# Cross-attention and mixture-of-experts kernel: two sorted groups instead of one, and expert tiles among the jobs of the last batch

**Profile.** The page is one execution under the profiler, slowest core; times in us unless marked ns, Lnnn a source line. Parts: engine busy times, 40 slices in busy tenths (PEclk is TensorE's granted clock), DMA queues, the critical chain, the costliest instruction groups (busy, mean ns, idle before and its releaser), DMA issues. The chain is left out here.

```text
span 192.3 us, 4497 instructions
## 1 busy us (share of the span) xinstructions
PE 173.9 (90%) x1524; PEld 120.3 (63%) x1524; DVE 113.1 (59%) x404; ACT 80.8 (42%) x176; POOL 87.6 (46%) x124
## 2 busy tenths in 40 slices
PE   7879888999999999999999996976929999999993
PEld 2556665776866866877877773745716447766650
DVE  0394955357788788648548579175386464443343
ACT  2254356666646647647546656622000013322300
POOL 7446161500940941941901268884022004777780
PEclk9999999999999999999999999995555799999999
DMA  5999999999999999999998023441102676789700
GB/s 146 232 351 330 305 403 401 393 379 376 400 386 406 349 402 403 400 397 396 404 396 336 30 110 113 161 171 65 44 0 110 166 219 194 175 250 318 243 5 27
DMA packets 20839, 49.97 MB, mean 260 GB/s; under 512 B 3111, under 2 KB 8079, under 8 KB 20817
## 3 DMA queue, kind: packets, MB, share of 16 engines
q1 hardware_dynamic: 17840, 43.48, 64.4%
q0 software_dynamic: 2128, 5.53, 7.6%
q10 hardware_dynamic: 850, 0.68, 1.3%
HBM read 12.31 MB, written 38.28 MB: 263 GB/s over the span
## 5 line engine op out<-in xcount | busy, mean ns | idle before, releaser
L524 ACT ACTIVATE probs<-s_ps 77x512 f32<-77x512 f32 x64 | 32.7, 590 | 19.8 <-PE s_ps L933 19.7
L624 DVE TENSOR_REDUCE smax<-bank 128x4 f32<-128x308 f32 x64 | 26.1, 470 | 16.4 <-PE bank L910 16.4
L410 POOL DMA_INDIRECT out_dram<-ys,xs x21 | 20.7, 986 | 20.9 <-DVE ys L761 16.3
L339 POOL TENSOR_TENSOR rstd<-mv,minus_half 128x2 f32<-128x2 f32 x8 | 5.8, 719 | 47.3 <-DVE mv L595 47.3
L929 PE MATMUL s_ps<-qT,kz 32*77 32x256 f32 x256 | 23.5, 390 | 0.6 <-ACT nmaxT L495 0.6
L532 ACT COPY xsT<-s_ps 128x256 f32<-128x256 f32 x21 | 7.7, 372 | 27.6 <-PE s_ps L1057 27.6
L394 POOL DMA_INDIRECT sorted_x<-xrow,row x14 | 13.9, 996 | 11.6 <-DMA sorted_x<-zeros 4.8
L949 PE MATMUL bank<-probs,vaug 77*32 77x256 f32 x256 | 17.1, 385 | 0.0
L979 PE MATMUL bank<-xnT,wq_sb 128*128 128x256 f32 x64 | 15.4, 384 | 1.9 <-ACT xnT L473 1.0
L1066 PE MATMUL bank<-we_sb,xsT 128*128 x56 | 15.4, 397 | 0.3 <-ACT xsT L532 0.3
L910 PE MATMUL bank<-kz,qT 32*128 32x154 f32 x256 | 15.1, 300 | 0.0
(11 more groups left out here) (136 smaller groups left out, 330.2 us busy)
## 6 DMA issues: line engine op xcount, KB each, us to landing
sorted_x<-zeros SPq DMA_DIRECT2D x15, 2056.0 KB, 26.7
xs<-sorted_x SPq DMA_DIRECT2D x21, 257.0 KB, 3.3
x_sb<-in_x_dram SPq DMA_DIRECT2D x8, 256.0 KB, 8.0
we_sb<-in_L_ffn_expert_w_dram SPq DMA_DIRECT2D x8, 256.0 KB, 5.1
we_last<-in_L_ffn_expert_w_dram SPq DMA_DIRECT2D x8, 128.0 KB, 5.2
ctx_sb<-in_ctx_dram ACTq DMA_DIRECT2D x2, 231.0 KB
out_dram<-ys,xs POOLq DMA_INDIRECT x21, 3.5
wq_sb<-in_L_xattn_Wq_dram SPq DMA_DIRECT2D x1, 256.0 KB, 5.2
```

Source lines behind the costliest of these rows:

```text
L410: g.indirect_dma_start(out_rows[:, :], bass.IndirectOffsetOnAxis(ap=xs[n % RING][:, TOKEN:TOKEN + 1].bitcast(U32), axis=0), ys[n % RING][: ...
L524: a.activation(probs[:, n % U].rearrange("p r s -> p (r s)"), s_ps[r][0:SK, :], ACT.Exp).then_inc(S["exp"], 1)
L624: v.tensor_reduce(smax[:, i, 4 * r:4 * r + 4], bank_of["mx", b, k][:, 0:4 * SK].rearrange("p (h k) -> p h k", k=SK), AX_X, ALU.max).then_i ...
```

**Old kernel.**

- time, median of 3 (lowest to highest): 195.17 us (193.84 to 195.38)
- profiled execution: 194.02 us, its span 192.3 us
- TensorE matmuls (PE) busy: 173.9 us, 90%
- VectorE (DVE) busy: 113.1 us, 59%
- ScalarE (ACT) busy: 80.8 us, 42%
- GpSimd (POOL) busy: 87.6 us, 46%
- mean granted TensorE clock: 0.946 of full speed

**Task.**

```
x   = x + xattn(layernorm(x), ctx)          # x (8, 256, 256), ctx (8, 77, 192), 16 heads of 16, float32
h   = layernorm(x)                          # 2048 tokens of 256
p   = softmax(h @ router_w + router_b)      # 8 experts
idx, gate = argmax(p), max(p)
out = x + gate * (h @ expert_w[idx] + expert_b[idx])
```

**Patch.** The sorted tokens form two groups, batches zero to three and four to six, each with its own array and list of tiles: 15 slots for the first (8 + 7) and 13 for the second (6 + 7). Within a group two experts share a region, one growing up from its start and one growing down from its end, so that the arrays have 5376 and 4352 rows in place of 15360. The lists take 13 counted steps on VectorE in place of 8 (the code of the list itself, the fills and the constants is cut below). The ring has eight slots in place of ten. Batches zero to four are scattered one in each of the steps two to six, batches five and six in the tail. Batch five's transpose for the router and its routing, and the output projection of batch six, move from step seven into the tail; there tiles zero to three stand singly between the jobs of batches five to seven, tiles four to seven behind the last `rank`, then four dense jobs, the other twenty tiles and four dense jobs. VectorE runs the tail in a written order of its own.

```diff
@@ -38,7 +38,7 @@
 
 
 
-    GROUPS = (range(0, B - 1),)
+    GROUPS = (range(0, 4), range(4, B - 1))
     NG = len(GROUPS)
     group_of = {b: g for g in range(NG) for b in GROUPS[g]}
     CAP = [len(g) * SQ for g in GROUPS]
...
+    ZT = 2
+
+    NOBODY = [NE // 2 * n for n in REGION]
+    FT = [6 if n // P % 3 == 1 else 2 for n in NOBODY]
+    FILLS = [(n // P + ZT) // ft for n, ft in zip(NOBODY, FT)]
+    RING = 8
...
-    SCATTERS = {5: (0, 1), 6: (2, 3, 4), 7: (5,)}
+    SCATTERS = {b + 2: (b,) for b in range(B - 3)}
...
 
             m, f, k = step + MAXI, step + FRONT, step + BACK
             if step == L:
-                plan = [("pv", k, 1), ("S", L, 0), ("S", L, 1), ("oT", k, 0), ("oT", k, 1), ("x2T", k - 1, 0),
-                        ("S", L, 2), ("aT", k, 0), ("S", L, 3), ("lg", k - 1, 0), ("wo", k, 0), ("pv", L, 0),
-                        ("pv", L, 1), ("rank", k - 1, 0)]
+                plan = [("pv", k, 1), ("S", L, 0), ("S", L, 1), ("oT", k, 0), ("oT", k, 1), ("S", L, 2), ("S", L, 3),
+                        ("pv", L, 0), ("aT", k, 0), ("pv", L, 1)]
...
 
-        TAIL = [("oT", L, 0), ("oT", L, 1), ("x2T", E, 0), ("aT", L, 0), ("lg", E, 0), ("wo", L, 0), ("rank", E, 0),
-                ("x2T", L, 0), ("lg", L, 0), *dense(0, 5), *tiles(0, ST), *dense(5, U)]
+        TAIL = [("x2T", E - 1, 0), ("oT", L, 0), ("oT", L, 1), ("wo", E, 0), ("aT", L, 0), *tiles(0, 1), ("wo", L, 0),
+                ("lg", E - 1, 0), *tiles(1, 2), ("x2T", E, 0), *tiles(2, 3), ("x2T", L, 0), ("lg", E, 0),
+                ("lg", L, 0), ("rank", E - 1, 0), *tiles(3, 4), ("rank", E, 0), *tiles(4, 8), *dense(0, 4),
+                *tiles(8, ST), *dense(4, U)]
 
...
                                     ALU.add).then_inc(S["xbias"], 1)
                 if valid(k) and k < E:
                     norm2(k)
-                elif k == E:
-                    spread2(k)
                 if step >= 0 and valid(f + 2):
                     norm1(f + 2)
...
                     take_x2T(n)
                 elif kind == "aT":
                     take_aT(n)
-                elif kind == "rank" or (kind == "lg" and n not in group_of):
-                    exp_logits(n)
+                elif kind == "lg" and n == L:
+                    for b in range(E - 1, B):
...
                 v.tensor_tensor(ohg[:, t0:t1], cand[:, t0:t1], idx[:, t0:t1].unsqueeze(2).broadcast_to([P, T, NE]),
                                 ALU.is_equal).then_inc(rt, 1)
+                if b in group_of:
+                    dve.wait_ge(rt, 6)
+                    v.tensor_tensor(oh[:, b, 0:T], ohg[:, t0:t1], sign[:].unsqueeze(1).broadcast_to([P, T, NE]),
+                                    ALU.mult).then_inc(S["oh"], 1)
 
             def gates(b):
...
                 if valid(f + 2):
                     first_moments(f + 2)
+                if step == L:
+                    continue
...
                     neg_max(m)
-                if valid(k - 1) and step < L:
+                if valid(k - 1):
                     ranked(k - 1)
                 if valid(k):
                     residual(k)
                 if valid(k - 1):
-                    if step == L:
-                        ranked(k - 1)
-                        norm2(k)
                     gates(k - 1)
                     rows(k - 1)
                 for g in range(NG):
...
 
+            divide(L)
+            residual(E)
+            take_y(0)
+            residual(L)
+            take_y(1)
+            norm2(E)
+            take_y(2)
+            norm2(L)
+            for b in range(E - 1, B):
+                route(b)
+            take_y(3)
+            for b in range(E - 1, L):
+                ranked(b)
+                gates(b)
+                rows(b)
+            gates(L)
+            shares(L)
             for kind, n, i in TAIL:
-                if kind == "oT" and i == T - 1:
-                    divide(n)
-                elif kind == "lg":
-                    route(n)
-                    if n not in group_of:
-                        gates(n)
-                        shares(n)
-                elif kind == "rank":
-                    ranked(n)
-                    if n == E:
-                        norm2(L)
-                    gates(n)
-                    rows(n)
-                    if n == GROUPS[-1][-1]:
+                if kind == "dense":
+                    take_dense(n)
+                elif kind == "tile" and n > 3:
+                    take_y(n)
+                    if n == 5:
                         tile_list(NG - 1)
-                elif kind == "wo":
-                    residual(n)
-                elif kind == "dense":
-                    take_dense(n)
-                elif kind == "tile":
-                    take_y(n)
```

More of the change, by code:

```diff
@@ L48, in xattn_moe_kernel @@
     ST = sum(SLOTS)
-    ZT, FT = 2, 8
-    FILLS = [(NE * cap // P + NE) // FT for cap in CAP]
-    RING = 10
+    REGION = [cap + 2 * P for cap in CAP]
+    ZT = 2
[3 more added lines that the diff above has]
+    RING = 8
     X2, GATE, TOKEN, ROW = DM, 2 * DM, 2 * DM + 1, 2 * DM + 2
@@ L63, in xattn_moe_kernel @@
     out_rows = out.rearrange("b s d -> (b s) d")
-    sorted_x = [nc.dram_tensor(f"sorted_x{g}", (NE * CAP[g] + NE * P, ROW), F32, kind="Internal").ap()
+    sorted_x = [nc.dram_tensor(f"sorted_x{g}", (NOBODY[g] + ZT * P, ROW), F32, kind="Internal").ap()
                 for g in range(NG)]
@@ L88, in xattn_moe_kernel @@
         iota_rows = [sb(f"iota_rows{g}", [P, NE, GT[g]]) for g in range(NG)]
-        region = [sb(f"region{g}", [P, NE]) for g in range(NG)]
+        sign = sb("sign", [P, NE])
+        back128 = sb("back128", [1, NE])
+        lowest = [sb(f"lowest{g}", [1, NE]) for g in range(NG)]
+        steps_of = sb("steps_of", [1, max(SLOTS), NE])
         half_of = sb("half_of", [P, RG, PAR])
@@ L148, in xattn_moe_kernel @@
         filled = [sb(f"filled{g}", [P, NE]) for g in range(NG)]
+        counted = [sb(f"counted{g}", [P, NE]) for g in range(NG)]
         row_e = sb("row_e", [P, T, NE])
@@ L156, in xattn_moe_kernel @@
         past = [sb(f"past{g}", [1, SLOTS[g], NE]) for g in range(NG)]
-        before_it = [sb(f"before_it{g}", [1, SLOTS[g], NE]) for g in range(NG)]
+        here = [sb(f"here{g}", [1, SLOTS[g], NE]) for g in range(NG)]
+        place = [sb(f"place{g}", [1, SLOTS[g], NE]) for g in range(NG)]
+        first_of = [sb(f"first_of{g}", [1, NE]) for g in range(NG)]
         exp_f = sb("exp_f", [1, ST])
         exp_of = sb("exp_of", [1, ST], I32)
-        rest = sb("rest", [1, NG, NE])
+        rest = [sb(f"rest{g}", [1, NE]) for g in range(NG)]
         tile_f = sb("tile_f", [1, ST])
@@ L285, in _ @@
                 for n in range(FILLS[g]):
-                    sp.dma_start(sorted_x[g][n * FT * P:(n + 1) * FT * P].rearrange("(p a t) d -> p a t d", p=P, t=ZT),
-                                 zeros[:].unsqueeze(1).broadcast_to([P, FT // ZT, ZT, ROW])).then_inc(s_zfill[g], 16)
+                    sp.dma_start(sorted_x[g][n * FT[g] * P:(n + 1) * FT[g] * P].rearrange("(p a t) d -> p a t d", p=P, t=ZT),
+                                 zeros[:].unsqueeze(1).broadcast_to([P, FT[g] // ZT, ZT, ROW])).then_inc(s_zfill[g], 16)
             for g in range(NG):
@@ L292, in _ @@
                 for n in range(FIRST[g], FIRST[g] + SLOTS[g]):
-                    first = nc.sync.value_load(tile_row[0:1, n:n + 1], min_val=0, max_val=NE * CAP[g] + (NE - 2) * P)
+                    first = nc.sync.value_load(tile_row[0:1, n:n + 1], min_val=0, max_val=NOBODY[g])
                     if n >= RING:
@@ L369, in _ @@
                    allow_small_or_imprecise_dtypes=True).then_inc(S["sort_c"], 1)
-            for n in range(NG):
-                g.iota(iota_rows[n][:], pattern=[[CAP[n], NE], [P, GT[n]]], base=0, channel_multiplier=0,
+            g.iota(sign[:], pattern=[[0, NE // 2], [-2, 2]], base=1, channel_multiplier=0,
+                   allow_small_or_imprecise_dtypes=True).then_inc(S["sort_c"], 1)
+            g.iota(back128[:], pattern=[[0, NE // 2], [2 * P, 2]], base=-P, channel_multiplier=0,
+                   allow_small_or_imprecise_dtypes=True).then_inc(S["sort_c"], 1)
+            for odd in range(2):
+                g.iota(steps_of[:, :, odd:NE:2], pattern=[[P - 2 * P * odd, max(SLOTS)], [0, NE // 2]], base=0,
+                       channel_multiplier=0, allow_small_or_imprecise_dtypes=True).then_inc(S["sort_c"], 1)
+            for n in range(NG):
+                for odd in range(2):
+                    g.iota(iota_rows[n][:, odd:NE:2], pattern=[[REGION[n] * (1 - 2 * odd), NE // 2], [P, GT[n]]],
+                           base=odd * (1 - REGION[n]), channel_multiplier=0,
+                           allow_small_or_imprecise_dtypes=True).then_inc(S["sort_c"], 1)
+                g.iota(lowest[n][:], pattern=[[REGION[n], NE // 2], [REGION[n] - P, 2]], base=0, channel_multiplier=0,
                        allow_small_or_imprecise_dtypes=True).then_inc(S["sort_c"], 1)
```

(72 more changed lines are left out.)

**After the run.** Slower: a run takes 5.2% more time than it did.

The changed kernel takes 203.29 us (median; 202.20 to 204.02) against 195.10 us for the kernel before in the same set: a ratio of 1.052 (95% interval 1.046 to 1.059), slower by 8.2 us. The profiled execution took 204.02 us, with a span of 202.3 us, 10.0 us more than that of before.

A forecast was written before the change was run, and what follows sets the result against it. The loop was taken as bound by TensorE up to about 127 us, with the change acting after it. Terms -11 - 1.5 + 8.5 + 1.2, about -3 us, gave 192.2 us from 195.17, range 188.8 to 196.2.

The forecast's parts named there:

- The change hardly touches the loop: Loop over the batches, up to about 127 us: bound by TensorE, hardly touched by the change; no cost counted.
- The scatters spread over earlier steps: Loop: with shorter work in step seven, scatters spread over earlier steps may give 1 to 2 us more.
- The gaps in the tail: Batch seven's chain, 127.5 to 146.4 us: some 14 us of idle time and slow clock; single tiles bring back 11.
- the shorter step: Step seven: its shorter work, together with the spread scatters, may give 1 to 2 us; the sum takes 1.5.
- The two waits of 1.3 us for VectorE: Tail: two holes of about 1.4 us stay where batches six and seven's transposes wait for VectorE behind a tile's eviction.
- The clock did not hold: Tail: with the gaps filled by single tiles the granted clock should hold; the slow clock had taken 7 us.
- Seven more tiles: Tail: lists of 15 and 13 slots replace one of 21; seven tiles more at 1.21 us cost 8.5 us.
- The ring of eight: Late tiles: slot round trip about 11 us, 1.37 us per tile over eight slots; last dozen tiles cost 1 to 2 us.
- GpSimd's stores: Late tiles: stores come every 1.28 us at best and now stand behind two late scatters.
- The sum: Whole kernel: -11 - 1.5 + 8.5 + 1.2, about -3 us, 192.2 us from 195.17.
- The slower course named in the forecast: Tail: 20 late tiles at 1.37 us or more, chain delayed, only 7 of 14 us back; 197.5 us; over 1% slower 0.21.

The follow-up runs named there:

- two edited kernels: Changed kernel with only the scatters moved behind the bias addition: 198.82 us, ratio 1.027; changed kernel with only ten ring slots: 197.85 us, ratio 1.026.

**Why the prediction was wrong.**

The main cause of the slower time is the loop over the batches, which the forecast had set aside. Two pieces of work that the change moved there hold up VectorE in the path of TensorE, and batch seven's scores start 6.7 us later (the copy of its row maxima comes at 121.95 us, not 115.28). With both undone (the list moved to the last step, step seven, and the scatters behind the addition that they had delayed), and nothing else, the copy comes at 115.19 us and the ratio to the kernel before falls to 1.007, from 1.042 for the changed kernel in the same set (it was 1.052 in the first).

- **"The change hardly touches the loop": this step failed.** The forecast put the loop at nothing; it measured 6.7 us. The jobs of TensorE there are the same, but not those of VectorE and GpSimd. The first group's list of tiles, 3.4 us of small VectorE operations, stands ahead of batch seven's maxima; TensorE waits 2.6 us for them, its granted clock falls behind the wait (a mean of 0.89 in that step, 1.5 us more of busy time), and the step takes 15.3 us where the kernel before has 11.3. With the list alone moved to step seven, that step takes 11.3 us again. VectorE's 59% busy share said nothing on this: the list had to run where the next operation in VectorE's order was one that TensorE waits for.
- **The scatters spread over earlier steps were counted as a gain; they cost 2.5 us.** Two scatters, 2.5 us on GpSimd, push its addition of the output bias into the routing, from a moment when it held up VectorE as well (1.31 us) but nothing waited for that. One routing operation then lasts 1.65 or 1.89 us, not 0.17, until the addition ends, and two steps take 15.40 and 15.64 us, not 14.29. With the scatters behind the addition both are 14.29 us again; but that alone gained nothing in the loop, since the addition then met the list (18.0 us for the last step).
- **The gaps in the tail: right in kind, somewhat too large.** The forecast had 12.5 us come back (11 of idle and slow time, 1.5 from the shorter step). With the loop's delay undone, TensorE comes to the first late tile 39.77 us after the copy of maxima, against 42.04 in the kernel before, with eight tiles more (1.26 us each in the kernel before, 26.45 / 21) and one dense job less (1.72 us): 2.3 + 10.1 - 1.7, or about 10.6 us. The two waits of 1.3 us for VectorE were there as forecast. The clock did not hold: in the changed kernel it fell to half, 1.2 GHz, from 148 to 152 us, and tiles three to seven took 8.1 us; in two edited kernels, where it stayed at 2.4 GHz, they took 6.0.
- **Seven more tiles: right, as far as it can be read.** 8.5 us were forecast, from a stretch of 25.5 us that is a little short of the 21 tiles; the whole of it took 26.45 us, which makes 1.26 us a tile and 8.8 us for seven. No run has the tiles alone.
- **The ring of eight: the pace was right, its cost too small.** About 11 us were forecast for a slot to come round, and in the profile it took 9.5 and then 11.3 us; but this was put at 1.2 us in all. At full clock the twenty late tiles took 26.9 to 28.2 us in four profiles with eight slots, and 23.9 and 24.65 us in two with ten. In the pair that differs in the ring alone (both edits of the loop, eight or ten slots) they took 26.94 and 24.65 us: 2.3 us, and 1.3% in the ratios. GpSimd's stores, 1.27 us apart, are a part of a slot's round trip: with both edits of the loop and eight slots the chain of waits goes over them, one behind the other, from 157.6 to 166.9 us. What share is theirs no run separates. In the first profile a wait of 2.1 us for a load was followed by 4 us at a clock of 0.53 and 0.61, which cost another 1.7 us or so.
- **The sum.** Forecast: -12.5 + 8.5 + 1.2, about -3 us. Measured in the tail, without the loop's delay and with eight slots: -10.6 + 8.8 + 1.7 (26.94 less 20 x 1.26), about nothing in the profiles, and by the ratio of 1.007 a loss of 0.7%. So the idea of the change at best broke even with eight slots, and the delay of the loop is the main loss. With the two edits of the loop and ten slots the kernel takes 191.81 us against 192.96, a ratio of 0.994.

The slower course named in the forecast, 197.5 us, had the ring and a delayed chain in the tail as its cause; the ring was a part, the loop was not in it. Its own terms (-7 - 1.5 + 8.5, and 20 x 0.16 us for the ring) add up to 198.4 us. What decides in which executions the clock falls between the tiles stays open: in two edited kernels it held there and in three it fell, with the same jobs of TensorE.

**What to carry to other kernels.**

When work moves to another place, follow it on every engine that gets it, not only on the busiest one: VectorE ran this loop in its written order, and 3.4 us of small operations ahead of one that frees a bank cost the bottleneck 2.6 us of waiting and 1.5 us of slower clock, although VectorE was busy for only 59% of the span. Undo suspected causes alone and together: here moving the list alone gained 1.4% of the time of the kernel before, moving the scatters alone 1.6% (nothing of it in the loop), neither clear of noise, and both together 3.5%, because one delay hid behind the other. Size a ring by its longest round trip over the work of one tile: 9.5 to 11.3 us over 1.2 us for one tile (23.92 / 20, where TensorE set the pace) is eight to nine and a half slots; eight left waits, and ten only one, of 1.0 us, in that kernel.

**What the runs showed of the hardware.**

A small VectorE operation can last as long as an elementwise operation of GpSimd that runs beside it. In the changed kernel it was a step of the routing on 16 columns (0.17 us, there 1.65 and 1.89), in the edited ones steps of the list (1.33 us for 0.26, 1.86 for 0.18, 1.04 for 0.16); each ended within 0.2 us after GpSimd's addition over 512 columns. All of these take two tensors from SBUF. An operation with one tensor was held up in the same way: in the kernel before, the one on `mv` (2 columns, 0.16 us elsewhere) lasted 1.31 us beside the addition. During scatters with no addition right behind them, the same kinds of operation kept their 0.15 to 0.27 us.

The Trainium skill states the rule in "SBUF — State Buffer", section "Who interferes with whom": a VectorE instruction with two inputs in SBUF and a GpSimd instruction that reads SBUF exclude each other, and whichever issues first holds the other off for its whole length. The traces agree on the exclusion, with 1.65 and 1.89 us. By the recorded starts they differ on who comes first: those two operations began 0.33 and 0.58 us ahead of the addition's recorded start, still during the scatter in front of it, and waited all the same. GpSimd's recorded spans are called rough by the profile itself, so the traces do not tell when it took hold. What they add is the price: the wait costs nothing while the addition falls where VectorE has time, and 1.1 to 1.35 us a step once two scatters shift it by 2.5 us.
